# Products of field pairs: the pairs among five streamed fields moved from the end of the order to its start

### What does this kernel compute?

```python
# x: (2048, 24, 128) f32, W: (276, 128, 128) f32
pairs = list(itertools.combinations(range(24), 2))   # 276 pairs (i, j), i < j
pi, pj = (pairs[:, 0], pairs[:, 1])
p = einsum('bpe,pef->bpf', x[:, pi, :], W) * x[:, pj, :]
```

### What was edited?

The number of streamed fields goes from four to five, 0 to 4. The ten pairs among these five come first, in the rows 0: 1,2,3,4; 1: 2,3,4; 2: 3,4; 3: 4. Then come the rows 22 down to 0 with the partners that stay on chip, 5 to 23, so that the last five rows have 19 pairs each. Seven fields are requested ahead of the first pair: 0 to 4, then 23 and 22, with the W chunks 1 and 2 issued between the first of them. Fields 0 to 3 are loaded a second time for their late rows; field 4 keeps its page until its own late row has been split. That makes 28 fields read. From then on a W chunk is requested at the first chance that its slot allows, three chunks ahead rather than two. The numbers of the loads' semaphores follow.

```diff
--- before.py
+++ after.py
@@ -8,7 +8,7 @@
 BLOCK = 512
 HALF = 1024
 PAGES = 24
-STREAMED = 4
+STREAMED = 5
 X_SLOTS = 5
 W_CHUNK = 4
 W_SLOTS = 3
@@ -26,10 +26,9 @@
 
 
     def __init__(self, fields):
-        late = range(STREAMED)
-        rows = [(i, list(range(max(i + 1, STREAMED), fields))) for i in range(fields - 2, -1, -1)]
-        rows[-1] = (0, rows[-1][1] + list(late)[1:])
-        rows += [(i, list(late)[i + 1:]) for i in late[1:-1]]
+        s = STREAMED
+        rows = [(i, list(range(i + 1, s))) for i in range(s - 1)]
+        rows += [(i, list(range(max(i + 1, s), fields))) for i in range(fields - 2, -1, -1)]
         self.rows = rows
         self.pairs = [(i, j) for i, js in rows for j in js]
         assert sorted(self.pairs) == [(i, j) for i in range(fields) for j in range(i + 1, fields)]
@@ -43,15 +42,15 @@
         end_of_use = {}
         for q, (i, j) in enumerate(self.pairs):
             end_of_use[j] = q
-        first_again = self.first[fields - 2]
+
 
 
         loads = [[] for _ in range(n + 1)]
-        loads[0] += [(fields - 2, 1), (fields - 1, 1)]
-        for r, (i, js) in enumerate(rows[1:fields - 1], 1):
-            loads[max(0, self.first[r] - X_AHEAD)].append((i, 1))
-        for f in range(1, STREAMED):
-            loads[first_again + 3 + f].append((f, 2))
+        loads[0] += [(f, 1) for f in range(s)] + [(fields - 1, 1), (fields - 2, 1)]
+        for r in range(s, len(rows)):
+            i = rows[r][0]
+            if i != s - 1:
+                loads[self.first[r] - X_AHEAD].append((i, 2 if i < s else 1))
         self.loads = loads
 
 
@@ -73,10 +72,12 @@
                 self.field_page[f, nth] = page
                 self.load_after[f, nth] = stores[page]
                 self.load_freed[f, nth] = freed.pop(page, 0)
-                if f < STREAMED and nth == 1:
-                    at = self.first[[i for i, _ in rows].index(f)]
+                if f >= s:
+                    at = end_of_use[f]
                 else:
-                    at = end_of_use[f]
+
+                    splits = [self.first[r] for r, (i, _) in enumerate(rows) if i == f]
+                    at = splits[-1] if nth == 2 or f == s - 1 else max(splits[0], end_of_use.get(f, 0))
                 gone.setdefault(at, []).append(page)
             page = free.pop(0)
             self.piece_page.append(page)
@@ -85,15 +86,14 @@
             stores[page] += 1
         self.stores = stores
 
-    def field_load(self, q):
-
-        i, j = self.pairs[q]
-        return (j, 2 if j < STREAMED else 1)
-
     def row_load(self, r):
 
         i = self.rows[r][0]
-        return (i, 1 if [k for k, _ in self.rows].index(i) == r else 2)
+        return (i, 2 if r > STREAMED - 1 and i < STREAMED - 1 else 1)
+
+    def loaded(self, f, nth):
+
+        return 16 * (nth - (f == self.rows[0][0]))
 
 
 def pair_products_kernel(nc, x, w, out):
@@ -157,11 +157,10 @@
                 sp.dma_start(page[k][:, cols(b)], x[first, :, cols(b)]).then_inc(x_first[b], 16)
                 if b == 0:
                     load_w(0)
-            for c in range(1, W_SLOTS):
-                if c == 1:
-                    for f, nth in plan.loads[0][1:]:
-                        load_x(f, nth)
-                load_w(c)
+            for c, (f, nth) in enumerate(plan.loads[0][1:], 1):
+                load_x(f, nth)
+                if c < W_SLOTS:
+                    load_w(c)
 
             for q in range(PAIRS):
                 k = plan.piece_page[q]
@@ -264,7 +263,7 @@
                 if r == 0:
                     act.wait_ge(x_first[b], 16)
                 elif b == 0:
-                    act.wait_ge(x_loaded[f], 16 * nth)
+                    act.wait_ge(x_loaded[f], plan.loaded(f, nth))
                 if g >= X_SLOTS:
 
                     rr, bb = divmod(g - X_SLOTS, NB)
@@ -282,8 +281,8 @@
                 if q:
                     for f, nth in plan.loads[q]:
                         load_x(f, nth)
-                c = q // W_CHUNK + W_SLOTS - 1
-                if q % W_CHUNK == 1 and W_SLOTS <= c < CHUNKS:
+                c = q // W_CHUNK + W_SLOTS
+                if q % W_CHUNK == 1 and c < CHUNKS:
                     load_w(c)
                 r = plan.row_of[q]
                 if r + 1 < ROWS:
@@ -304,17 +303,16 @@
                                         x_hi[g % X_SLOTS][:].bitcast(f32), ALU.subtract).then_inc(x_split_dve, 1)
 
             split_x(0, DVE_BLOCK)
-
-            landed = {(plan.rows[0][0], 1)}
+            landed = set()
             for q in range(PAIRS):
                 r = plan.row_of[q]
                 if r + 1 < ROWS and q == plan.last[r]:
                     split_x(r + 1, DVE_BLOCK)
-                f, nth = plan.field_load(q)
-                k, src = plan.piece_page[q], page[plan.field_page[f, nth]]
-                if (f, nth) not in landed:
-                    dve.wait_ge(x_loaded[f], 16 * nth)
-                    landed.add((f, nth))
+                f = plan.pairs[q][1]
+                k, src = plan.piece_page[q], page[plan.field_page[f, 1]]
+                if f not in landed:
+                    dve.wait_ge(x_loaded[f], plan.loaded(f, 1))
+                    landed.add(f)
                 if plan.page_stores[q]:
                     dve.wait_ge(page_sent[k], 16 * plan.page_stores[q])
                 if plan.piece_after[q]:
```

### Where does the old version spend its time?

One profiled execution on the slowest core, in us unless ns is written; L12 is line 12 of the kernel. 1 busy time (PEld: TensorE's weight loads), 2 busy tenths in 40 slices (PEclk: granted clock), 3 DMA queues, 4 the chain that ended last, 5 costly groups with the idle time before them and its releaser, 6 DMA issues.

```text
span 826.3 us, 9277 instructions
## 1 busy us (share of the span) xinstructions
PE 770.4 (93%) x3312; PEld 621.1 (75%) x3312; DVE 680.0 (82%) x579; ACT 140.8 (17%) x377; POOL 232.1 (28%) x355
## 2 busy tenths in 40 slices
PE   2999999999999999999898998989999989999994
PEld 1787888788888877777786776867877868878783
DVE  0898999798999979697886978969969869878885
ACT  3331221122121201021211112112112112121011
POOL 3644332232231313131311313113113113131123
PEclk8899999999999999999999999999999999999998
DMA  7799999999999999999999999999999999999999
GB/s 292 305 416 422 423 424 421 422 424 418 420 425 420 424 418 425 418 425 418 424 423 400 417 415 385 401 414 378 414 407 395 421 380 402 418 397 406 424 427 382
DMA packets 54477, 336.42 MB, mean 407 GB/s; under 512 B 6048, under 2 KB 6048, under 8 KB 15904
## 3 DMA queue, kind: packets, MB, share of 16 engines
q1 hardware_dynamic: 41760, 295.45, 86.2%
q10 hardware_dynamic: 12672, 40.38, 12.7%
HBM read 46.40 MB, written 289.41 MB: 406 GB/s over the span
## 4 chain that ended last, share of the span: by engine, by line
PE 45%; DMA 42%; DVE 8%; issue 2%; POOL 1%; ACT 1%; SPq 0%; ACTq 0%; DVEq 0%
DMA out_dram<-page 30%; PE prod_ps L232 15%; PE prod_ps L233 15%; PE prod_ps L234 15%; DMA w_sb<-w_dram 12%; DVE page L327 7%; POOL x_lo L196 1%; DVE x_lo L303 1%; ACT x_hi L272 0%; ACT w_hi L259 0%; DVE page L332 0%; SPq L151 0%; SPq L157 0%; POOL w_lo L188 0%; ACTq L251 0%
## 5 line engine op out<-in xcount | busy, mean ns | idle before, releaser
L327 DVE TENSOR_TENSOR page<-prod_ps,page 128x1024 f32<-128x1024 f32 x550 | 649.4, 1217 | 103.0 <-DMA out_dram<-page 73.2
L232 PE MATMUL prod_ps<-x_hi,w_hi 128*128 128x512 f32 x1104 | 437.2, 396 | 44.2 <-DVE page L327 18.7
L233 PE MATMUL prod_ps<-x_lo,w_hi 128*128 128x512 f32 x1104 | 432.4, 392 | 0.0
L234 PE MATMUL prod_ps<-x_hi,w_lo 128*128 128x512 f32 x1104 | 432.2, 391 | 0.0
L232 PEld LDWEIGHTS prod_ps<-x_hi,w_hi 128*128 128x128 f32 x1104 | 208.5, 189 | 107.6 <-issue 35.7
L188 POOL TENSOR_TENSOR w_lo<-w_sb,w_hi 128x128 fp32r<-128x128 f32 x276 | 129.2, 470 | 559.8 <-ACT w_hi L259 540.2
L234 PEld LDWEIGHTS prod_ps<-x_hi,w_lo 128*128 128x128 f32 x1104 | 208.7, 189 | 44.2
L233 PEld LDWEIGHTS prod_ps<-x_lo,w_hi 128*128 128x128 f32 x1104 | 208.9, 189 | 41.2
L259 ACT CAST w_hi<-w_sb 128x128 fp32r<-128x128 f32 x276 | 81.2, 299 | 651.4 <-PE prod_ps L234 528.0
L196 POOL TENSOR_TENSOR x_lo<-page,x_hi 128x512 fp32r<-128x512 f32 x75 | 103.8, 1388 | 21.5 <-ACT x_hi L272 18.9
L272 ACT CAST x_hi<-page 128x512 fp32r<-128x512 f32 x100 | 61.0, 621 | 18.9 <-PE prod_ps L234 13.2
## 6 DMA issues: line engine op xcount, KB each, us to landing
out_dram<-page SPq DMA_DIRECT2D x275, 1024.0 KB, 12.2
page<-x_dram ACTq DMA_DIRECT2D x22, 1024.0 KB, 10.3
w_sb<-w_dram ACTq DMA_DIRECT2D x66, 256.0 KB, 7.8
page<-x_dram SPq DMA_DIRECT2D x4, 1024.0 KB, 10.3
page<-x_dram SPq DMA_DIRECT2D x4, 256.0 KB, 4.3
out_dram<-page SPq DMA_DIRECT2D x4, 256.0 KB, 7.8
w_sb<-w_dram SPq DMA_DIRECT2D x3, 256.0 KB, 13.5
```

The source lines that it names most:

```text
L232: nc.tensor.matmul(prods[:, cols(b)], hi[:], x_hi[g % X_SLOTS][:], start=True, stop=False)
L233: nc.tensor.matmul(prods[:, cols(b)], hi[:], x_lo[g % X_SLOTS][:], start=False, stop=False)
L234: nc.tensor.matmul(prods[:, cols(b)], lo[:], x_hi[g % X_SLOTS][:], start=False, stop=True).then_inc(prod_ready, 1)
L327: nc.vector.tensor_tensor(page[k][:, half], prod_ps[q % 2][:, half], src[:, half], ALU.mult).then_inc(piece_done, 1)
```

### How long did it take before?

| | before |
|---|---|
| time, median of 3 runs | 829.54 us (829.27 to 829.61) |
| the profiled execution's own time | 828.13 us |
| its span in the profile | 826.3 us |
| TensorE (PE) busy | 770.4 us, 93% |
| VectorE (DVE) busy | 680.0 us, 82% |
| moved by DMA | 336.42 MB, of it 46.40 MB read and 289.41 MB written |
| fields read, each 1 MB | 27 |

### What was expected?

The prediction took the DMA transfers, full at 421 GB/s, to set the pace where the change acts. Its sum was 829.5 - 7 - 6 - 1.5 + 2.5 = 817.5 us; it forecast 817 us, range 809 to 825.

### Did it help?

Run time went down by 1.2%.

The changed kernel takes 819.1 us (median of four runs, 818.72 to 822.19); the kernel before took 829.58 us beside it, 10.5 us more. The ratio of the means is 0.9882, 95% interval 0.9857 to 0.9907: 1.2% faster. The span of the profiled execution fell from 826.3 to 816.8 us, by 9.5 us, although 1.05 MB more are moved.

A forecast was written before the change was run, and what follows sets the result against it.

The forecast's parts named there:

- The start: First 30 us: seven whole fields queued instead of five and earlier pairs move about 3 MB more, 7 us gained.
- The late pages: Last five rows, one page more for products: about half of 12.5 us back, 7 us, less 1 us for field 4.
- the 1 us forecast: Rows before the last five: field 4 now holds a page there, costing 1 us.
- the late loss: From 475 to 785 us: 404 GB/s, 12.5 us lost, while VectorE waits for pages to be stored.
- The end: End of the kernel: short rows lose about 2.5 us; ending on a long row gives back 1.5 us.
- The extra field: Reads over the whole kernel: one field more is read, 1.05 MB, costing 2.5 us.
- W chunks requested sooner: W chunks requested four pairs sooner: matters little while transfers are the limit.

### Why was the prediction right, and where its terms were off?

The forecast was 817 us, from 809 to 825, and the measured time is 819.1 us. The mechanism held: transfers set the pace, the start had a hole, late there are too few pages.

- **What caused the gain.** The main cause is the fuller start: in the first 30 us 11.2 MB move instead of 7.8 MB, 3.4 MB or 8.0 us at the full rate of 422 GB/s, of 9.5 us between the two spans. With the start filled but four fields still streamed, the kernel took 823.67 us; with five fields streamed but the old start, 827.56 us; with both 819.1 us, from 829.6 us. So the filled start gives more than half of the gain by itself, and the fifth field the rest: without it the new order ran at 406 GB/s from 351 to 475 us, where the kernel before had 418 and the changed kernel 414.
- **The start, forecast at 7 us: right.** The forecast laid the hole to the late second W chunk and the missing stores, and filled it with seven fields queued instead of five and with earlier work. Nearly all of the 3.4 MB are three more fields landed by 30 us; the stores, which start at 15.1 us instead of 23.5 us, land behind them. Either half of the change closes most or all of the hole. Issuing the first fields and W chunks in turn, with the old order of pairs, moved 9.8 MB and took 823.69 us. The new order of pairs with the old order of requests moved the full 11.2 MB and took 818.82 us, although the second W chunk took 17.51 us to land: seven fields and the stores of the first row, whose four pairs one W chunk serves, keep the transfers going. How much seven fields would do in the old order was not tried. So in the new order the requests in turn add nothing measurable.
- **The late pages, forecast at 7 us less 1 us: too large.** From 475 to 785 us the rate rose from 404 to 409 GB/s, 3.7 us instead of 7; from 351 to 475 us, in rows where field 4 now holds a page, it fell from 418 to 414 GB/s, 1.2 us, as the 1 us forecast. That is 2.5 us instead of 6. The step that failed is the count that one page more gives back half of the late loss. One page more takes the stores under way from 2.4 to 3 by an estimate from the stores' landing times, where the full stretch has 8. The size is rough: each rate is that of one execution, and another run of the changed order, with the same pages late, had 403 GB/s there. The mechanism is shown: with 23 pages instead of 24 in the changed kernel, and nothing else changed, the time rose to 826.0 us (ten runs, 824.64 to 829.04), nearly all of it lost after 351 us.
- **The end, forecast to give back 1.5 us: wrong in sign.** The forecast took a loss of 2.5 us before from a row that runs 0.7 us past the span's end; up to the end, and against the full rate, it is 1.9 us before and 2.9 us after. The step that failed is that a long last row would end better than the short ones: the last stretch ran at 403 GB/s before and 384 GB/s after. In the changed kernel the matrix engine is busy without a break from 794.8 to 807.8 us and the transfers move 397 GB/s, just what it delivers, with nothing left to read; the kernel before moved 428 GB/s in such a stretch because stores were still queued. This is read from the two traces; no run tests it.
- **The extra field, 2.5 us: worked out, not measured alone.** With it the gains and losses of all stretches, each as rate difference times length, add up to 8.7 of the 9.5 us.
- **W chunks requested sooner, forecast as of no matter: right.** With the earlier requests taken out of the changed kernel it took 818.74 us.
- **Not in the sum:** 30 to 165 us rose from 420 to 424 GB/s, 1.3 us.

The sum of the parts as they were read is 8.0 + 1.3 + 0.4 (from 165 to 351 us) - 1.2 + 3.7 - 1.0 - 2.5 = 8.7 us; the forecast's terms add up to 12.0 us, and it leaned to 12.5. That the total came this near is in part luck: the late pages and the end gave 6.0 us less than forecast, and 2.7 us more at the start and up to 351 us made up for nearly half of that.

That the full rate, 421 to 424 GB/s, is a limit of the transfers is what this kernel shows over 300 us on end: the matrix engine's busy time from 165 to 351 us fell from 181.67 to 172.14 us, and the rate stayed. The Trainium skill, DMA: Bandwidth & Descriptors, section "Where 436 GB/s comes from", puts a ceiling of 435 GB/s on the ports into SBUF, and a lower one of about 358 GB/s per core on memory, a stack's rate divided by two cores. With one core running, the 422 GB/s of this trace lie just under the first and above the second, so the measurement decides; no run here had a second core at work.

### What carries over to other kernels?

Where transfers are the limit, count the bytes moved in each stretch against the full rate: the stretches that fall short are the whole of what can be gained without moving fewer bytes, and a wait in the chain that lies in a full stretch was worth nothing here. The next limit may be near: the matrix engine is busy 769.8 of the 816.8 us of the changed kernel. A transfer-bound kernel is hurt at its start if little can be stored yet: queue enough inputs to last until the first results are stored, and choose an order that makes several products from the first inputs and one chunk of weights. Buffers kept for reuse and buffers for results in flight come from one pool: reading one more input again can pay when it leaves a buffer for one more store in the queue; here it paid 3 to 5 us.

### What did the runs show of the hardware?

- The rate of the transfers falls while the DMA engines still count as busy: at a DMA share of 1.00 the changed kernel moved 409 GB/s from 475 to 785 us, and 422 GB/s at 1.01 from 165 to 351 us. The share alone would have hidden the loss.
- A store's time from issue to landing went against the rate, not with it: its median was 24.0 us where the changed kernel moved 422 GB/s, 8.4 us late at 409 GB/s, and 5.8 us late with one page fewer at 406 GB/s. By an estimate, stores times landing time over the length of the stretch, 8, 3 and 2 stores were under way. A short landing time went with a short queue, not with a quick path. It does not give the rate by itself: one execution of the changed order had 8.0 us at 403 GB/s.
- With the same kernel the late rate differs from one execution to the next: with the old order of requests in the changed kernel three executions took 818.7 to 818.8 us and one 824.85 us, and in that one the stretch from 475 to 785 us ran at 403 GB/s. What decides it was not found.
